# Expert part on 256-slot tiles, with stationary weights in one fixed place and gate and up in alternating halves

## The chip, the cores and the metric

The kernel runs on one core of a Trainium2 chip. The metric is device time in microseconds of one execution, with the median of three runs as the kernel's time. The trace is of one further execution, and its own time stands beside its span below.

## The reference, cut to what matters

8 x 1024 = 8192 tokens of 256 numbers are normalised (`xn`). One branch is a diagonal linear recurrence over time between two 256 x 256 products. The other is a router with two of eight experts for each token, each expert a gated network of width 512. The result is `x + s * silu(y)`.

```
logits = xn @ Wr + br;  w, idx = top_k(logits, 2);  w = softmax(w)
gate = einsum('bsh,ehi->besi', x, W1);  up = einsum('bsh,ehi->besi', x, W3)
h = silu(gate) * up
y = einsum('besi,eih->besh', h, W2)          # then the sum over the two experts chosen, by w
```

## The kernel before

**Stages.** First the tokens are normalised and stored as rows in DRAM (`xn_rows`), the router's choices are made and each of the 16384 (token, expert) pairs gets a slot in a list sorted by expert. The list is cut into tiles of slots that belong to one expert each. Then comes the expert part, one tile after the other: fetch the tile's rows by index, multiply, and store the results by index (`y_rows`). Meanwhile VectorE also runs the recurrence's scans, one on each of the first 32 tiles. Last, the results are read back, mixed and added to x.

**Tiles.** A tile is 128 slots. There are 2 * 64 + 8 = 136 of them (`SLOT_TILES`), whatever the router chooses, since every expert's list is padded.

**High and low parts.** Every product is done in a fast format of fewer bits, in three terms: high part by high part, high by low, low by high. So ScalarE copies each operand into that format (`xh`, `hh`, `W_sb`) and VectorE subtracts the copy from the original (`xl`, `hl`, the low half of `W_sb`). On TensorE the helper `three` issues the three terms of a product, lines L1066 and L1070.

**One tile on TensorE** (`expert_step` there, software pipelined): gate of tile i+1 (6 matmuls of 512 columns), four transposes of tile i's h (L1119), up of tile i+1 (6 of 512), two transposes of the rows of tile i+2 (L1088), and the down product of tile i (12 of 256 columns). In gate and up the tokens are the stationary operand and the weights stream past, so h comes out with the tokens on the partitions and has to be transposed before the down product.

**ScalarE on the same tile:** look whether tile i is the first of its expert (`split_high_next`, a table entry read into a register and a branch), copy `hh` of tile i (L600), `silu` of tile i+1 (L584), `xh` of tile i+2 (L580), copy the down product to `y_sb` (L610). VectorE: `hl` (L838), `xl` (L811), silu(gate) * up (L816). GpSimd gathers rows (L398), scatters results (L406) and makes the low parts of W1 and W3 (L384).

**Weights** have two places in `W_sb`. While one expert is worked on, the next one's parts are written to the other place, and tables (`tile_woff`, `tile_expert`, `tile_first`) tell each engine where to read.

**What sets the order.** Each engine runs its own program in the order written. Engines wait for each other by semaphores that only count up. Nothing reorders the instructions of ScalarE or VectorE, so what stands behind a wait there waits too.

Of the kernel before, what the change touches and what calls it, by code (L numbers as in the profile page):

```python
# [23 lines left out]
P = 128  # L24
BATCH, SEQ, D = 8, 1024, 256
# [11 lines left out]
SLOT_TILES = 2 * TILES + E  # L37
# [4 lines left out]
LO_AT, W_SET = W_COLS, 2 * W_COLS  # L42
CT_DVE = 2
PIECE = W_COLS // 3
# [3 lines left out]
XG_RING, Y_RING, OH_RING, YY_RING = 4, 4, 8, 4  # L48
# [14 lines left out]
def build(nc, x, log_A, B_w, B_b, C_w, C_b, Wr, br, W1, W3, W2, out):  # L63
# [11 lines left out]
    with ctx:  # L75
# [12 lines left out]
        tile_expert = sb("tile_expert", [P, SLOT_TILES], i32)  # L88
        tile_woff = sb("tile_woff", [P, SLOT_TILES], i32)
        tile_first = sb("tile_first", [P, SLOT_TILES], i32)  # L90
# [6 lines left out]
        with ExitStack() as head:  # L97
# [12 lines left out]
            minus_val = sb("minus_val", [P, 1], f32, head)  # L110
        with ExitStack() as mid:
            raw = sb("raw", [P, W_COLS], f32, mid)
            W_sb = sb("W_sb", [P, 2 * W_SET], f32r, mid)
            xg = sb("xg", [P, XG_RING, D], f32, mid)
            xh = sb("xh", [P, KD * P], f32r, mid)
            xl = sb("xl", [P, KD * P], f32r, mid)
            hbuf = sb("hbuf", [P, I], f32, mid)
            hh = sb("hh", [P, KI * P], f32r, mid)
            hl = sb("hl", [P, KI * P], f32r, mid)
            y_sb = sb("y_sb", [P, Y_RING, D], f32, mid)  # L120
            gi_ring = sb("gi_ring", [P, XG_RING], i32, mid)
            si_ring = sb("si_ring", [P, Y_RING], i32, mid)
# [33 lines left out]
        zero_bf = late(SLOT_TILES // 2, bf16)  # L156
# [18 lines left out]
        pool_t, pool_u, pool_v = (tab[0][:, n * SLOT_TILES:(n + 1) * SLOT_TILES] for n in range(3))  # L175
# [6 lines left out]
        ps_gate, ps_up, ps_xT, ps_hT, ps_y = bank[0], bank[1], bank[2], bank[3], (bank[4], bank[5])  # L182
# [23 lines left out]
        raw_loaded, w_high, w_ready = sem("raw_loaded"), sem("w_high"), sem("w_ready")  # L206
        w2_high, w2_ready = sem("w2_high"), sem("w2_ready")
        gi_ready, si_ready = sem("gi_ready"), sem("si_ready")
# [3 lines left out]
        hT_psum, hh_ready, hl_ready = sem("hT_psum"), sem("hh_ready"), sem("hl_ready")  # L212
# [24 lines left out]
        def _(eng):  # L237
# [19 lines left out]
            W1_v = W1.rearrange("e (k p) i -> p e k i", p=P)  # L257
            W3_v = W3.rearrange("e (k p) i -> p e k i", p=P)
            W2_v = W2.rearrange("e (k p) d -> p e k d", p=P)

            def load_weights(e):
                for at, n, w, src in ((0, KD, I, W1_v), (W3_AT, KD, I, W3_v), (W2_AT, KI, D, W2_v)):
                    eng.dma_start(raw[:, at:at + n * w].rearrange("p (k i) -> p k i", k=n),
                                  src[:, bass.ds(e, 1), :, :].rearrange("p a k i -> p (a k) i")).then_inc(raw_loaded, 16)

            eng.wait_ge(bx_psum, 2 * 3)
            load_weights(0)
            with eng.Fori(1, E) as e:
                eng.wait_ge(w_ready, e)
                eng.wait_ge(w2_ready, e)  # L270
                load_weights(e)


            eng.wait_ge(w_ready, E)
            eng.wait_ge(w2_ready, E)
# [12 lines left out]
            eng.wait_ge(tile_done, SLOT_TILES)  # L288
            for q in range(Y_RING):
                eng.wait_ge(y_stored[q], 16 * SLOT_TILES // Y_RING)  # L290
# [20 lines left out]
        def _(eng):  # L311
# [13 lines left out]
            eng.memset(zero_bf, 0.0)  # L325
# [38 lines left out]
            eng.tensor_scalar(pool_v, iota_f, starts[:, 1:2], None, ALU.is_ge)  # L364
            link(eng.tensor_scalar(pool_t, iota_f, starts[:, 1:2], None, ALU.is_ge))
            for e in range(2, E):
                link(eng.tensor_scalar(pool_u, iota_f, starts[:, e:e + 1], None, ALU.is_ge))
                eng.tensor_tensor(pool_v, pool_v, pool_u, ALU.add if e % 2 else ALU.subtract)
                link(eng.tensor_tensor(pool_t, pool_t, pool_u, ALU.add))
            eng.tensor_scalar(tile_woff[:, :], pool_v, float(W_SET), None, ALU.mult)  # L370
            link(eng.tensor_copy(tile_expert[:, :], pool_t))
            link(eng.tensor_scalar(pool_t, iota_f, starts[:, 0:1], None, ALU.is_equal))
            for e in range(1, E - 1):
                link(eng.tensor_scalar(pool_u, iota_f, starts[:, e:e + 1], None, ALU.is_equal))
                link(eng.tensor_tensor(pool_t, pool_t, pool_u, ALU.add))
            eng.tensor_copy(tile_first[:, :], pool_t).then_inc(tiles_ready, 1)


            def split_low(e, w):

                for n in range(2):
                    wait_apart(eng, w_high, e * 2 + n + 1)
                    at = w + n * PIECE
                    last = eng.tensor_tensor(W_sb[:, bass.ds(at + LO_AT, PIECE)], raw[:, n * PIECE:(n + 1) * PIECE],  # L384
                                             W_sb[:, bass.ds(at, PIECE)].bitcast(f32), ALU.subtract)
                last.then_inc(w_ready, 1)

            def split_low_next(i):
                first = eng.value_load(tile_first[0:1, bass.ds(i, 1)], min_val=0, max_val=1)
                with eng.If(first > 0):  # L390
                    e = eng.value_load(tile_expert[0:1, bass.ds(i, 1)], min_val=0, max_val=E - 2)
                    w = eng.value_load(tile_woff[0:1, bass.ds(i, 1)], min_val=0, max_val=W_SET)
                    split_low(e + 1, W_SET - w)

            def gather(i, r):
                eng.tensor_copy(gi_ring[:, r:r + 1], gather_idx[:, bass.ds(i, 1)]).then_inc(gi_ready, 1)  # L396
                wait_apart(eng, gi_ready, i + 1)
                eng.indirect_dma_start(out=xg[:, r, :], out_offset=None, in_=xn_rows,  # L398
                                       in_offset=bass.IndirectOffsetOnAxis(ap=gi_ring[:, r:r + 1], axis=0))\
                   .then_inc(xg_loaded[r], 16)  # L400

            def scatter(i, r):
                eng.tensor_copy(si_ring[:, r:r + 1], scatter_idx[:, bass.ds(i, 1)]).then_inc(si_ready, 1)
                wait_apart(eng, si_ready, i + 1)
                wait_apart(eng, y_ready, i + 1)
                eng.indirect_dma_start(out=y_rows, out_offset=bass.IndirectOffsetOnAxis(ap=si_ring[:, r:r + 1], axis=0),  # L406
                                       in_=y_sb[:, r, :], in_offset=None, bounds_check=2 * T - 1, oob_is_err=False)\
                   .then_inc(y_stored[r], 16)
# [5 lines left out]
            for i in range(XG_RING):  # L414
                gather(i, i)
            for i in range(XG_RING):
                wait_apart(eng, xT_psum, i + 1)
                gather(i + XG_RING, i)
                if i == 0:
                    split_low(1, W_SET)  # L420
                else:
                    split_low_next(i)
# [770 lines left out]
```

## Time and profile before

| | |
|---|---|
| median of 3 runs | 928.48 us (927.62 to 929.33) |
| the profiled execution | 927.39 us, span 925.7 us |
| TensorE matmul busy | 859.3 us, 4860 matmuls |
| expert part, by TensorE's rows | 158.09 to 844.79 us |
| mean granted TensorE clock | 0.982 of full speed |

The span is from the first to the last instruction. Busy time of pipelined matmuls overlaps, so the pace of TensorE is read from starts: the start of a group of matmuls, less the start of the group before it, divided by their number.

### The profile page before, as it was taken

The page shows a single profiled execution, that of the slowest core. Times are in us where ns is not written, and L with a number is a line of the kernel's source. Part 1 is how long each engine was busy: PE and PEld are TensorE (multiplying, and loading weights), DVE is VectorE, ACT ScalarE, POOL GpSimd, SP SyncE. Part 2 cuts the span into 40 slices and gives each one's busy share as a digit, 9 for nine tenths or more (in the row PEclk, how much of TensorE's full clock was granted, in tenths as well). Part 3 has the DMA queues.
Part 4 walks back from the last instruction along what each step waited for, and adds up shares of the span by engine and source line. Part 5 has one row for each costly group of instructions (what it writes and reads, how often), then busy time and mean ns, then how long its engine had stood idle before and what let it go on. Part 6 is the DMA issues. An engine that isn't in the chain of part 4 may idle for free.

```text
span 925.7 us, 22168 instructions
## 1 busy us (share of the span) xinstructions
PE 859.3 (93%) x4860; PEld 701.9 (76%) x4861; DVE 474.1 (51%) x1072; ACT 385.9 (42%) x820; POOL 427.0 (46%) x692
## 2 busy tenths in 40 slices
PE   4899994999999989999999999999999999998796
PEld 3444442888878878888888888888888888886685
DVE  6848995755565633333333433333433333332997
ACT  4754673433343423333433433343444333332442
POOL 3312603665666665545465654445555554541000
PEclk9999997999999989999999999999999999999899
DMA  8942002311131131111131221111131111112997
GB/s 252 327 160 69 0 0 92 102 52 56 52 107 57 49 113 57 51 57 53 54 108 62 98 70 52 56 55 52 50 119 47 57 57 57 51 44 89 363 384 255
DMA packets 65402, 89.94 MB, mean 97 GB/s; under 512 B 7262, under 2 KB 52835, under 8 KB 65380
## 3 DMA queue, kind: packets, MB, share of 16 engines
q1 hardware_dynamic: 51092, 54.80, 17.6%
q0 software_dynamic: 13056, 34.62, 11.6%
q10 hardware_dynamic: 1232, 0.28, 0.2%
q8 instruction: 7, 0.11, 0.1%
q14 instruction: 15, 0.12, 0.0%
HBM read 56.12 MB, written 34.60 MB: 98 GB/s over the span
## 4 chain that ended last, share of the span: by engine, by line
PE 74%; issue 9%; DVE 5%; DMA 5%; POOL 3%; POOLq 1%; ACT 1%; ACTq 1%; DVEq 0%; SPq 0%
PE bank L1066 36%; PE bank L1070 18%; PE bank L1165 5%; PE bank L1119 5%; PE bank L1006 3%; PE bank L1088 3%; DMA x_sb<-L_attn_x 2%; DMA xg<-xn_rows,gi_ring 1%; DMA yy<-y_rows 1%; POOL W_sb L384 1%; PE bank L968 1%; PE bank L1161 1%; DVE h_sb L775 1%; PE bank L1046 1%; DVE stats L652 1%
## 5 line engine op out<-in xcount | busy, mean ns | idle before, releaser
L1066 PE MATMUL bank<-W_sb,xh 128*128 x1088 | 310.0, 407 | 2.4 <-DVE xl L811 2.3
L838 DVE TENSOR_TENSOR hl<-bank,hh 128x512 fp32r<-128x512 f32 x136 | 94.0, 691 | 283.4 <-ACT hh L600 266.2
L406 POOL DMA_INDIRECT y_rows<-y_sb,si_ring x136 | 142.6, 1049 | 187.9 <-ACT y_sb L610 115.7
L1066 PEld LDWEIGHTS bank<-W_sb,xh 128*128 128x128 f32 x1088 | 187.2, 191 | 27.0 <-issue 3.5
L398 POOL DMA_INDIRECT xg<-xn_rows,gi_ring x136 | 149.3, 1098 | 113.0 <-POOL gi_ring L396 98.9
L1066 PE MATMUL bank<-W_sb,hh 128*128 x1088 | 164.1, 293 | 9.4 <-ACT hh L600 9.4
L1070 PE MATMUL bank<-W_sb,xl 128*128 x544 | 169.8, 393 | 0.0
L600 ACT ACTIVATE hh<-bank 128x512 fp32r<-128x512 f32 x136 | 81.1, 596 | 187.7 <-PE bank L1119 172.1
L1066 PEld LDWEIGHTS bank<-W_sb,hh 128*128 128x128 f32 x1088 | 139.4, 190 | 11.5 <-issue 11.1
L1070 PEld LDWEIGHTS bank<-W_sb,xl 128*128 128x128 f32 x544 | 102.7, 189 | 24.1
L610 ACT ACTIVATE y_sb<-bank 128x256 f32<-128x256 f32 x136 | 52.3, 384 | 145.1 <-PE bank L1070 136.4
L811 DVE TENSOR_TENSOR xl<-bank,xh 128x256 fp32r<-128x256 f32 x136 | 57.7, 425 | 101.1 <-ACT xh L580 52.9
L816 DVE TENSOR_TENSOR hbuf<-hbuf,bank 128x512 f32<-128x512 f32 x136 | 92.1, 677 | 5.4 <-PE bank L1070 5.3
L1070 PE MATMUL bank<-W_sb,hl 128*128 x544 | 87.9, 284 | 0.0
L580 ACT ACTIVATE xh<-bank 128x256 fp32r<-128x256 f32 x136 | 52.2, 384 | 81.1 <-PE bank L1088 74.9
L584 ACT ACTIVATE hbuf<-bank 128x512 f32<-128x512 f32 x136 | 80.7, 593 | 2.4 <-PE bank L1070 2.4
L1119 PE MATMUL bank<-ident,hbuf 128*128 128x128 f32 x544 | 81.3, 272 | 0.0
L1119 PEld LDWEIGHTS bank<-ident,hbuf 128*128 128x128 f32 x544 | 67.6, 140 | 17.9
L1070 PEld LDWEIGHTS bank<-W_sb,hl 128*128 128x128 f32 x544 | 75.1, 192 | 0.1
L1088 PE MATMUL bank<-ident,xg 128*128 128x128 f32 x272 | 52.6, 275 | 18.5 <-DMA xg<-xn_rows,gi_ring 18.5
L1088 PEld LDWEIGHTS bank<-ident,xg 128*128 128x128 f32 x272 | 37.6, 140 | 37.5 <-DMA xg<-xn_rows,gi_ring 20.4
L1006 PE MATMUL bank<-xnT,BwT 128*128 128x512 f32 (+1 forms) x128 | 62.9, 610 | 1.1 <-issue 1.1
(172 smaller groups left out, 826.4 us busy)
## 6 DMA issues: line engine op xcount, KB each, us to landing
yy<-y_rows SPq DMA_DIRECT2D x32, 512.0 KB, 7.9
raw<-L_ffn_W SPq DMA_DIRECT2D x24, 512.0 KB
x_sb<-L_attn_x SPq DMA_DIRECT2D x16, 512.0 KB, 4.9
xn_rows<-scratch SPq DMA_DIRECT2D x16, 512.0 KB, 3.9
out<-x_sb SPq DMA_DIRECT2D x16, 512.0 KB, 7.6
xg<-xn_rows,gi_ring POOLq DMA_INDIRECT x136
y_rows<-y_sb,si_ring POOLq DMA_INDIRECT x136
h_sb<-L_attn_B_w ACTq DMA_DIRECT2D x1, 256.0 KB, 4.2
```

What stands on the lines that cost most here:

```text
L398: eng.indirect_dma_start(out=xg[:, r, :], out_offset=None, in_=xn_rows, in_offset=bass.IndirectOffsetOnAxis(ap=gi_ring[:, r:r + 1], axis=0))\
L406: eng.indirect_dma_start(out=y_rows, out_offset=bass.IndirectOffsetOnAxis(ap=si_ring[:, r:r + 1], axis=0), in_=y_sb[:, r, :], in_offset=No ...
L584: eng.activation(hbuf[:, :], ps_gate[:, :], ACT.Silu).then_inc(silu_ready, 1)
L600: eng.activation(hh[:, :], ps_hT[:, :], ACT.Copy).then_inc(hh_ready, 1)
L811: eng.tensor_tensor(xl[:, :], ps_xT[:, 0:KD * P], xh[:, :].bitcast(f32), ALU.subtract).then_inc(xl_ready, 1)
L816: eng.tensor_tensor(hbuf[:, :], hbuf[:, :], ps_up[:, :], ALU.mult).then_inc(h_ready, 1)
L838: eng.tensor_tensor(hl[:, :], ps_hT[:, :], hh[:, :].bitcast(f32), ALU.subtract).then_inc(hl_ready, 1)
L1006: last = eng.matmul(bank[2 * q + m][:, :], BwT[:, k, m * P:(m + 1) * P], xnT[:, bass.ds(c, 1), k, :].rearrange("p a c -> p (a c)"), start= ...
L1066: eng.matmul(o, a_high[:, k * P:(k + 1) * P], W(part, k), start=k == 0 and part == 0, stop=False)
L1070: last = eng.matmul(o, a_low[:, k * P:(k + 1) * P], W(0, k), start=False, stop=k == blocks - 1)
L1088: last = eng.transpose(ps_xT[:, k * P:(k + 1) * P], xg[:, r, k * P:(k + 1) * P], ident[:, :])
L1119: last = eng.transpose(ps_hT[:, k * P:(k + 1) * P], hbuf[:, k * P:(k + 1) * P], ident[:, :])
```

## The change

Tiles of 256 slots (`TW`), 71 of them (`EXP_TILES`), each gathered and scattered in two halves of 128. `gate_up` works with the weights as the stationary operand, 128 columns at a time, and 256 tokens streaming past. So h comes out already transposed, and the transposes of h are gone. Gate and up have two PSUM banks each, filled in the order gate 0, up 0, gate 1, up 1. A 512-column half of `h` is worked on as soon as it is there.

The weights have one place. ScalarE and VectorE overwrite W1 and W3 between two tiles (`next_x`) and W2 ahead of `hh` of the first tile of an expert (`expert_step`). GpSimd no longer makes low parts. The tables that were read by TensorE and GpSimd are gone, ScalarE and VectorE read `tile_first` twice for each tile. `y_sb` has two places of 256 slots where it had four of 128.

```diff
-SLOT_TILES = 2 * TILES + E
+TW = 2 * P
+EXP_TILES = 2 * T // TW + E - 1
+SLOT_TILES = EXP_TILES * TW // P
...
-LO_AT, W_SET = W_COLS, 2 * W_COLS
+W_PARTS = ((0, KD * I), (W3_AT, KD * I), (W2_AT, KI * D))
+LO_AT = W_COLS
...
-XG_RING, Y_RING, OH_RING, YY_RING = 4, 4, 8, 4
+XG_RING, Y_RING, OH_RING, YY_RING = 4, 2, 8, 4
...
+            W_sb = sb("W_sb", [P, 2 * W_COLS], f32r, mid)
+            xg = sb("xg", [P, XG_RING, 2, D], f32, mid)
+            xh = sb("xh", [P, KD * TW], f32r, mid)
+            xl = sb("xl", [P, KD * TW], f32r, mid)
+            hbuf = sb("hbuf", [P, 2, KI * TW], f32, mid)
+            hh = sb("hh", [P, KI * TW], f32r, mid)
+            hl = sb("hl", [P, KI * TW], f32r, mid)
+            y_sb = sb("y_sb", [P, Y_RING, 2, D], f32, mid)
...
-        ps_gate, ps_up, ps_xT, ps_hT, ps_y = bank[0], bank[1], bank[2], bank[3], (bank[4], bank[5])
+        ps_gate, ps_up, ps_xT, ps_y = (bank[0], bank[1]), (bank[2], bank[3]), bank[4], bank[5]
...
+            for e in range(E):
+                for n, (at, cols) in enumerate(W_PARTS):
+                    if e:
+                        eng.wait_ge(w_low[n], e)
+                    k = W_v[n].shape[2]
+                    eng.dma_start(raw[:, at:at + cols].rearrange("p (k i) -> p k i", k=k), W_v[n][:, e, :, :]).then_inc(raw_loaded[n], 16)
...
+            def gather(i):
+                for t in range(2):
+                    eng.indirect_dma_start(out=xg[:, i % XG_RING, t, :], out_offset=None, in_=xn_rows,
+                                           in_offset=bass.IndirectOffsetOnAxis(ap=gather_idx[:, 2 * i + t:2 * i + t + 1], axis=0))\
+                       .then_inc(xg_loaded[i % XG_RING], 16)
...
+            for i in range(EXP_TILES):
+                if i + XG_RING < EXP_TILES:
                     wait_apart(eng, xT_psum, i + 1)
+                    gather(i + XG_RING)
+                scatter(i)
...
+            def high(n):
+                at, cols = W_PARTS[n]
+                eng.activation(W_sb[:, at:at + cols], raw[:, at:at + cols], ACT.Copy).then_inc(w_high[n], 1)
...
+            def high_next(i, n, first):
                 with eng.If(first > 0):
+                    e = eng.value_load(tile_expert[0:1, bass.ds(i, 1)], min_val=1, max_val=E - 1)
+                    eng.wait_ge(raw_loaded[n], e * 16 + 16)
+                    high(n)
...
+            def keep_y(i, r, stored):
+                if stored is not None:
+                    eng.wait_ge(y_stored[r], stored)
+                eng.activation(y_sb[:, r, :, :], ps_y[:, :].rearrange("p (t d) -> p t d", t=2), ACT.Copy).then_inc(y_ready, 1)
+            def next_x(i):
+                first = is_first(i)
+                high_next(i, 0, first)
+                x_high(i)
+                high_next(i, 1, first)
...
+            def expert_step(i, r, stored=None, y=True, gate=True, xT=True):
+                if y:
+                    eng.wait_ge(tile_done, i)
+                    high_next(i, 2, is_first(i))
+                for n in range(2):
+                    eng.wait_ge(h_ready, 2 * i + (n + 1))
+                    eng.activation(hh[:, n * 512:(n + 1) * 512], hbuf[:, r, n * 512:(n + 1) * 512], ACT.Copy).then_inc(hh_ready, 1)
+                if gate:
+                    silu(i + 1, 1 - r, 0)
+                else:
                     keep_C()
+                if y:
+                    keep_y(i - 1, 1 - r, stored)
                 if gate:
+                    silu(i + 1, 1 - r, 1)
                 if xT:
...
+            def low(n):
+                at, cols = W_PARTS[n]
+                eng.tensor_tensor(W_sb[:, LO_AT + at:LO_AT + at + cols], raw[:, at:at + cols],
+                                  W_sb[:, at:at + cols].bitcast(f32), ALU.subtract).then_inc(w_low[n], 1)
...
+            def mul_up(i, r, n):
+                eng.wait_ge(silu_ready, 2 * i + (n + 1))
+                eng.wait_ge(up_psum, 2 * i + (n + 1))
+                half = hbuf[:, r, n * 512:(n + 1) * 512]
+                eng.tensor_tensor(half, half, ps_up[n][:, :], ALU.mult).then_inc(h_ready, 1)
...
+            def expert_step(i, r, w2=True, gate=True, xT=True):
+                if w2:
+                    low_next(i, 2, is_first(i))
+                for n in range(2):
+                    cols = slice(n * 512, (n + 1) * 512)
+                    eng.wait_ge(hh_ready, 2 * i + (n + 1))
+                    eng.tensor_tensor(hl[:, cols], hbuf[:, r, cols], hh[:, cols].bitcast(f32), ALU.subtract).then_inc(hl_ready, 1)
+                if gate:
+                    for n in range(2):
+                        mul_up(i + 1, 1 - r, n)
...
+            def product(o, w_at, done, half):
+                for m in range(2 * half, 2 * half + 2):
+                    part = o[m // 2][:, m % 2 * TW:(m % 2 + 1) * TW]
+                    for k in range(KD):
+                        at = w_at + k * I + m * P
+                        high, low = W_sb[:, at:at + P], W_sb[:, LO_AT + at:LO_AT + at + P]
+                        x_h, x_l = xh[:, k * TW:(k + 1) * TW], xl[:, k * TW:(k + 1) * TW]
+                        eng.matmul(part, high, x_h, start=k == 0, stop=False)
+                        eng.matmul(part, low, x_h, start=False, stop=False)
+                        last = eng.matmul(part, high, x_l, start=False, stop=k == KD - 1)
+                    if m % 2:
+                        last.then_inc(done, 1)
+            def gate_up(i, first=False):
                 eng.wait_ge(xl_ready, i + 1)
+                for half in range(2):
+                    if not first:
+                        eng.wait_ge(silu_ready, 2 * i + (half - 1))
+                    product(ps_gate, 0, gate_psum, half)
+                    if not first:
+                        eng.wait_ge(h_ready, 2 * i + (half - 1))
+                        eng.wait_ge(hl_ready, 2 * i - 1)
+                    product(ps_up, W3_AT, up_psum, half)
+            def down(i, first=False):
+                eng.wait_ge(hl_ready, 2 * i + 2)
+                if not first:
+                    eng.wait_ge(y_ready, i)
+                for t in range(2):
+                    o = ps_y[:, t * D:(t + 1) * D]
+                    for k in range(KI):
+                        at = W2_AT + k * D
+                        high, low = W_sb[:, at:at + D], W_sb[:, LO_AT + at:LO_AT + at + D]
+                        h_h, h_l = (h[:, k * TW + t * P:k * TW + (t + 1) * P] for h in (hh, hl))
+                        eng.matmul(o, h_h, high, start=k == 0, stop=False)
+                        eng.matmul(o, h_h, low, start=False, stop=False)
+                        last = eng.matmul(o, h_l, high, start=False, stop=k == KI - 1)
+                last.then_inc(tile_done, 1)
...
+            with loop(eng, 1, EXP_TILES - 2, XG_RING) as i0:
                 for n in range(XG_RING):
+                    i = i0 + n
+                    gate_up(i + 1)
+                    transpose_x((n + 3) % XG_RING, i0 * 8 - 8 + (32 if n == 0 else 64))
+                    down(i)
```

**TensorE, in the loop over the expert tiles.** In this and the next excerpt bank0 and bank1 take gate and up, bank2 the transposed rows, bank3 the transposed h, bank5 the down product. Before:

```order
L1066 ISA [waits xl_ready]
L1066 MATMUL bank0<-W_sb,xh 128x512
...
L1119 MATMUL bank3<-ident,hbuf 128x128 [waits hl_ready,h_ready]
L1119 MATMUL bank3<-ident,hbuf 128x128 x3
...
L1066 MATMUL bank1<-W_sb,xh 128x512
...
L1088 MATMUL bank2<-ident,xg 128x128 [waits xg_loaded3]
...
L1066 ISA [waits y_ready,hh_ready]
L1066 MATMUL bank5<-W_sb,hh 128x256
```

The same stretch of the change, where banks 0 and 1 are the halves of gate, 2 and 3 those of up, 4 the rows and 5 the down product:

```order
L1066 ISA [waits xl_ready]
L1056 MATMUL bank0<-xh,W_sb 128x256 [waits silu_ready]
...
L1056 MATMUL bank2<-xh,W_sb 128x256 [waits hl_ready,h_ready]
...
L1056 MATMUL bank1<-xh,W_sb 128x256 [waits silu_ready]
...
L1056 MATMUL bank3<-xh,W_sb 128x256 [waits hl_ready,h_ready]
...
L1045 MATMUL bank4<-ident,xg 128x128 [waits xg_loaded3]
L1045 MATMUL bank4<-ident,xg 128x128 x3
L1074 ISA
L1083 MATMUL bank5<-W_sb,hh 128x256 [waits y_ready,hl_ready]
```

The wait for `hl_ready` stood before the transposes and before the last third of the down product; now it stands before the first half of up, 12 matmuls into the tile, for the first half of the previous tile's `hl`.

**ScalarE, in the loop over the expert tiles.** Before, from the end of one tile to `hh` of the next:

```order
L610 ACTIVATE y_sb<-bank 128x256 [waits y_stored2,tile_done]
L559 ISA
L559 TENSOR_LOAD tile_first
L559 ISA x2
L560 COMPARE_AND_BRANCH
...
L600 ACTIVATE hh<-bank 128x512 [waits hT_psum]
L584 ACTIVATE hbuf<-bank 128x512 [waits gate_psum]
```

The change:

```order
L508 ISA [waits tile_done]
L508 TENSOR_LOAD tile_first
L508 ISA x2
L512 COMPARE_AND_BRANCH
...
L566 ACTIVATE hh<-hbuf 128x512 [waits h_ready]
L565 REGISTER_ALU
L566 ACTIVATE hh<-hbuf 128x512 [waits h_ready]
L534 ISA
L535 ACTIVATE hbuf<-bank 128x512 [waits gate_psum]
L539 ISA
L540 ACTIVATE y_sb<-bank 128x512 [waits y_stored0]
```

Before, the copy of `y_sb` waited for the down product (`tile_done`) and the table was read behind it; now the reading of the table itself waits for `tile_done`, and both copies of `hh` stand behind the branch.

## Rows read from the trace of the kernel before

**Rows 1.** The page, part 1: busy time of the engines

```profile
PE 859.3 (93%) x4860; PEld 701.9 (76%) x4861; DVE 474.1 (51%) x1072; ACT 385.9 (42%) x820; POOL 427.0 (46%) x692
```

**Rows 2.** Timeline of TensorE over one tile: start us, length us, engine, line, count

```profile
505.42 1.09 PE L1066 MATMUL bank<-W_sb,xh 128*128 x4
506.35 0.62 PE L1070 MATMUL bank<-W_sb,xl 128*128 x2
506.81 0.60 PE L1119 MATMUL bank<-ident,hbuf 128*128 128x128 f32 x4
507.17 1.17 PE L1066 MATMUL bank<-W_sb,xh 128*128 x4
508.17 0.62 PE L1070 MATMUL bank<-W_sb,xl 128*128 x2
508.63 0.38 PE L1088 MATMUL bank<-ident,xg 128*128 128x128 f32 x2
508.76 1.19 PE L1066 MATMUL bank<-W_sb,hh 128*128 x8
509.79 0.64 PE L1070 MATMUL bank<-W_sb,hl 128*128 x4
510.27 1.09 PE L1066 MATMUL bank<-W_sb,xh 128*128 x4
```

**Rows 3.** Timeline of ScalarE and VectorE over the same tile

```profile
505.62 0.38 ACT L610 ACTIVATE y_sb<-bank 128x256 f32<-128x256 f32 x1 [1.04 <-PE bank L1070]
507.45 0.60 ACT L600 ACTIVATE hh<-bank 128x512 fp32r<-128x512 f32 x1 [1.44 <-PE bank L1119]
508.08 0.69 DVE L838 TENSOR_TENSOR hl<-bank,hh 128x512 fp32r<-128x512 f32 x1 [2.45 <-ACT hh L600]
```

**Rows 4.** Timeline at the first two tiles

```profile
158.09 1.22 PE L1066 MATMUL bank<-W_sb,xh 128*128 x2 [1.12 <-DVE xl L811]
163.72 0.42 DVE L811 TENSOR_TENSOR xl<-bank,xh 128x256 fp32r<-128x256 f32 x1
164.38 0.72 PE L1066 MATMUL bank<-W_sb,xh 128*128 x2 [1.16 <-DVE xl L811]
```

**Rows 5.** Chain that ended last, from the last tile into the tail

```profile
844.31 0.48 PE bank L1070 x4
844.82 0.39 ACT y_sb L610
846.09 2.09 DMA y_rows<-y_sb,si_ring
```

**Rows 6.** Chain that ended last, around the last tile (ACTq: ScalarE's sequencer)

```profile
841.27 0.28 ACT y_sb L610
...
841.77 0.34 issue
...
842.16 0.13 issue
842.29 0.60 ACT hh L600
```

**Rows 7.** Timeline at a change of expert, ScalarE and VectorE

```profile
257.51 0.39 ACT L610 ACTIVATE y_sb<-bank 128x256 f32<-128x256 f32 x1 [1.05 <-PE bank L1070]
259.65 2.00 ACT L549 ACTIVATE W_sb<-raw 128x1024 f32 x2 [1.75 <-issue]
260.42 1.23 DVE L824 TENSOR_TENSOR W_sb<-raw,W_sb 128x1024 f32 x1 [0.24 <-DVE W_sb L822]
```

**Rows 8.** Three windows: us, busy us (count) by engine, PEclk, DMA share, GB/s

```profile
158.10:162.20 4.10, 4.10 (x10) 3.24 (x11) 0.00 (x0) 1.19 (x2) 2.13 (x3) 0.50 0.41 130
...
329.40:336.20 6.80, 4.82 (x30) 3.90 (x28) 1.71 (x3) 1.86 (x4) 4.09 (x6) 1.00 0.59 201
336.30:343.10 6.80, 4.90 (x19) 4.50 (x20) 1.02 (x2) 0.77 (x2) 3.81 (x7) 0.50 0.34 121
```

**Rows 9.** Timeline of TensorE just ahead of the slow window

```profile
338.20 0.69 PE L1088 MATMUL bank<-ident,xg 128*128 128x128 f32 x2 [3.99 <-DMA xg<-xn_rows,gi_ring]
```

More of the change, by code:

```diff
@@ L363, in _ @@
             eng.wait_ge(edges_psum, 1)
[L364 to L376, printed above, removed]
@@ L379, in split_low @@
[L379 to L393, printed above, removed]
@@ new lines, in _ @@
+            for table, part, test in ((tile_expert, pool_t, ALU.is_ge), (tile_first, pool_v, ALU.is_equal)):
+                link(eng.tensor_scalar(part, tile_no, starts[:, 1:2], None, test))
+                for e in range(2, E):
+                    link(eng.tensor_scalar(pool_u, tile_no, starts[:, e:e + 1], None, test))
+                    link(eng.tensor_tensor(part, part, pool_u, ALU.add))
+                eng.tensor_copy(table[:, :], part).then_inc(tiles_ready, 1)
+            def gather(i):
[3 more added lines that the diff above has]
+                       .then_inc(xg_loaded[i % XG_RING], 16)
@@ L612, in _ @@
[L612 to L622 removed]
+                    next_x(i + 2)
@@ new lines, in _ @@
+            x_high(0)
+            for n in range(2):
+                silu(0, 0, n)
+            next_x(1)
+            expert_step(0, 0, y=False)
+            for i in range(1, 3):
+                expert_step(i, i % 2)
+            with loop(eng, 3, EXP_TILES - 2, 2) as i0:
+                for n in range(2):
+                    expert_step(i0 + n, (n + 1) % 2, i0 * 16 - 16)
+            last = EXP_TILES - 1
+            expert_step(last - 1, 1, 32 * (last // 2 - 1), xT=False)
+            expert_step(last, 0, 32 * (last // 2 - 1), gate=False, xT=False)
@@ L852, in _ @@
+            for n in range(2):
+                eng.wait_ge(w_high[n], 1)
+                low(n)
+            x_low(0)
+            eng.wait_ge(w_high[2], 1)
+            low(2)
+            for n in range(2):
+                mul_up(0, 0, n)
+            next_x(1)
             eng.wait_ge(A_ready, 1)
@@ L1055, in _ @@
                     make_bx(s * 2 + (BX_BEFORE + q), q, True, between=some_pairs)
-            eng.matmul(ps_val[:, 0:SLOT_TILES], zero_bf[:, 0:P], zero_bf, start=False, stop=True).then_inc(table_psum, 1)
-            def three(o, a_high, a_low, w_at, w, width, blocks, after_high=None):
-                def W(part, k):
-                    return W_sb[:, bass.ds(w + (part * LO_AT + w_at + k * width), width)]
-                for k in range(blocks):
-                    for part in range(2):
-                        eng.matmul(o, a_high[:, k * P:(k + 1) * P], W(part, k), start=k == 0 and part == 0, stop=False)
-                if after_high is not None:
-                    after_high()
-                for k in range(blocks):
-                    last = eng.matmul(o, a_low[:, k * P:(k + 1) * P], W(0, k), start=False, stop=k == blocks - 1)
-                return last
@@ L1074, in _ @@
[L1074 to L1085 removed]
+            eng.matmul(ps_val[:, 0:SLOT_TILES], zero_bf[:, 0:P], zero_bf[:, :], start=False, stop=True).then_inc(table_psum, 1)
@@ L1154, in _ @@
+            gate_up(EXP_TILES - 1)
+            down(EXP_TILES - 2)
+            transpose_C()
+            down(EXP_TILES - 1)
             eng.wait_ge(scan_done, 4 * BATCH)
```

285 lines of the change are left out of this document (73 added, 212 removed).

## The prediction

> **What bounds the kernel now.** I read the page's first part first. TensorE's matmuls are busy for 93% of the span, every other engine for about half of it or less [rows 1]. So I went to TensorE's timeline in an undisturbed stretch of the expert part. The reader is to see there that each group starts before the one before it has ended, with no idle time in brackets, and that the pattern comes back after 510.27 - 505.42 = 4.85 us [rows 2]. In this part TensorE waits for nobody, and the other engines wait for it: ScalarE 1.44 us ahead of `hh` and VectorE 2.45 us ahead of `hl` [rows 3]. 136 tiles at 4.85 us are 659.6 us. The expert part runs from 158.09 [rows 4] to the end of the last down product, 844.31 + 0.48 = 844.79 [rows 5], which is 686.7 us. The other 27.1 us are stalls at the start, at changes of expert and at the end.
>
> **Prices on TensorE.** From starts [rows 2]: six 512-column matmuls in 506.81 - 505.42 = 1.39 us, 0.232 each. Four of 256 columns in 510.27 - 509.79 = 0.48 us, 0.12 each. What is left of the tile is for six transposes: 4.85 - 12 x 0.232 - 12 x 0.12 = 0.63 us, 0.105 each. 512 columns cost a little less than twice 256, so cutting gate and up into 256-column pieces costs something.
>
> **TensorE's work after.** A tile of 256 slots has 24 matmuls for gate, 24 for up and 24 for down, all of 256 columns, and four transposes of x: 72 x 0.12 + 4 x 0.105 = 9.06 us. Two tiles of before are 9.70. 71 tiles make 643.3 us, which is 16.3 us less than 659.6. The transposes of h alone were 4 x 136 x 0.105 = 57 us; 12 x (2 x 0.12 - 0.232) x 142 = 14 us go to the narrower matmuls, and the rest to padding, 142 halves where there were 136 tiles.
> The Trainium skill's page "TensorE: Matmul & The Clock Gate", section "Back-to-back issue gap", gives an isolated gap of columns / 2.4 + 2.5 ns, which is 109 ns at 256 columns. By it the work would be 71 x 72 x 0.011 = 56 us less. This trace has 0.12 at the full clock and a weight load ahead of every matmul, as the change has, so I take the row.
>
> **The wait that is added.** Before, `hh` of a tile was made from PSUM while up of the next tile ran, and `hl` was needed only for the last third of the down product. Now take the first matmul of gate of tile i+1 as zero. The matmuls before it are the down product of tile i-1. The first half of up of tile i+1 waits for the first half of `hl` of tile i. That one waits for `hh` of tile i. And `hh` stands on ScalarE behind the wait for the down product of tile i-1 and behind a table entry and a branch, since the copies go into the one buffer that this product reads. The chain, piece by piece:
> - Release of ScalarE by the end of the down product: gate's first group starts at 505.42 [rows 2] and `y_sb`, which waits for that same end, at 505.62 [rows 3]: 0.20 us.
> - Table entry, branch, start of `hh`. Before, this lay under the wait for the transposes. At the last tile it was bare, because the transposes had ended: 842.29 - 841.27 = 1.02 us, with 0.34 of unexplained issue time in it [rows 6]. Without that it is 0.68. These are the two bounds, and I take 0.85, between them.
> - `hh` of 512 columns 0.60, hop 508.08 - 507.45 - 0.60 = 0.03, `hl` 0.69 [rows 3]. Their source is now SBUF, not PSUM; I take the same durations.
> - From VectorE's end to the first matmul: 164.38 - 163.72 - 0.42 = 0.24 us [rows 4]. After an idle TensorE the second matmul comes late: two take 0.72 us [rows 4], one about 0.39 of it, a gap of 0.33 where 0.23 is usual. That adds 0.10.
> The chain is 0.20 + 0.85 + 0.60 + 0.03 + 0.69 + 0.24 = 2.61 us. What covers it is the first half of gate, 12 x 0.12 = 1.44 us. **TensorE stands still 2.61 - 1.44 + 0.10 = 1.27 us in every tile.** Tiles 2 to 70 have it: 69 x 1.27 = 87.6 us.
> Behind the waiting ScalarE stand silu of the first half of gate and `y_sb`. They come at about 2.8 us and later and nobody needs them before the second half of gate and the next down product, so they cost nothing. VectorE has the scan of the first 32 tiles in the time after `xl`, when it is idle. GpSimd has two gathers and two scatters in 10.3 us and loses its other work, the gathers run four tiles ahead: nothing.
>
> **Changes of expert.** Seven of them. W1 and W3 are overwritten while the second half of up, the transposes and the down product run (1.44 + 0.42 + 2.88 = 4.74 us). The path of that tile is a release, two table entries, a ScalarE copy of 1.0 us, a VectorE subtraction of 1.23 and `xl`: 0.20 + 0.85 + 0.6 + 1.0 + 0.03 + 1.23 + 0.69 = 4.6 us, prices as below. Just hidden, and if it weren't, a few tenths each. W2 isn't hidden, since it is overwritten ahead of `hh` on the chain above. It adds a second table entry, about 0.6 us (three entries and a wait took 259.65 - 257.51 = 2.14 us, one took 1.02 [rows 6, 7]), a copy of 1.0, a hop and the 1.23 us subtraction [rows 7], while 0.63 of `hh` falls under it: 2.1 us, 14.7 in all. The weights themselves arrive long before.
>
> **Start and end.** The first two tiles' gate came right after a long idle time, and until 162.2 the granted clock was 0.50 [rows 8], TensorE's 1.2 GHz, at which 256 columns take 0.213 us and not 0.12. The change starts there as well: some 3.7 us at that pace lose 1.7 us. Tile 1's rows wait for `xh` and `xl` with nothing beside them, 0.20 + 0.60 + 0.03 + 0.69 + 0.24 = 1.75 us. The last down product needs both halves of `hl` and is covered by four transposes only: 2.61 + 0.6 for the second half + 0.1 - 0.42 = 2.9 us. With the seven changes of expert these are 21.05 us, which take the place of the 27.1. Ahead of the first gate `xh` and `xl` are 512 columns wide, +0.4. Behind the last product `y_sb` is 0.2 longer and a second scatter is issued ahead of the 2.09 us landing [rows 5]. A scatter's preparation took 846.09 - 844.82 - 0.39 = 0.88 us and the issue itself up to as much again, so 0.9 to 1.8, and I take 1.4: +1.6 in all.
>
> **The sum** is made against the profiled execution's own 927.39 us: 927.4 - 16.3 - 27.1 + 87.6 + 21.05 + 0.4 + 1.6 = 994.7. The runs' median is 1.1 above the profiled execution, so I say 995. The bounds: the table entry at 0.68 or 1.02 is -12 or +12 us, a pace of 0.119 or 0.123 us (eight matmuls of `hh` and four of `hl`, 510.27 - 508.76 = 1.51 us, give 0.126 with the switch from the transposes in it) is -5 or +15, the changes of expert at half or one and a half times their price -7 or +7. The forecast's own range is 968 to 1018.
>
> **The rivals.**
> - *The wait is hidden* (the other side). If `hl` of the first half is there when the first half of gate ends, nothing but the saving is left: 994.7 - 87.6 = 907. It decides at (927.4 - 907) / 69 = 0.30 us of stall in a tile; the chain would have to be 0.97 us shorter than its rows. For it: the order of the operations on either side could let ScalarE look up its table early. Against it: the wait stands ahead of the look-up in the program, and `hh` and `hl` alone with their hops are 1.76 us. Chance 4%.
> - *The look-up is cheap.* The chain with nothing for it, 1.76 us, leaves 0.42 us of stall: 907 + 29 = 936. Against it [rows 6]. Chance 6% for 935 to 965.
> - *The clock falls at changes of expert.* The stall there is 1.3 + 2.1 = 3.4 us. Before, a gap of 3.99 us ahead of the transposes at 338.20 [rows 9] went with a granted clock of 0.50 for 6.8 us, where the window before had 1.00 [rows 8]. At 0.213 us for 0.12, 6.8 us lose 3.0, and seven of them 21: 1016. Chance 15%.
> The Trainium skill has this on the same page, section "HAM oscillation — how this bites in real kernels": idle gaps of TensorE bring its clock down to half, and each burst then starts slow. The trace agrees at one gap.
> - *The narrow matmuls get faster.* Before, most of them read their address from a register, now all addresses are fixed. If nothing were left but 256 columns at 2.4 GHz, 0.107 us, it would be 71 x 72 x 0.013 = 66 us less, 929. Against it: the four `hl` matmuls from which I have 0.12 read no register of their own [rows 2]. Chance 3%.
> With the skill's 0.109 from above it would be 995 - 56 = 939.
>
> **How the numbers follow.** The forecast has 72%. The predicted time is its 995. The range 962 to 1018 leaves out the hidden wait, the cheap look-up, the fast matmuls and a part of the clock's case. About 0.2% is what a measurement of this kernel can tell from no change. Slower: 72 + 6 + 15 + 3 = 96%, less 1 for a mix of small stalls: 95%. Within 0.2%: 1%. Faster: 4%.
>
> **What would show it.** In the trace after, TensorE's timeline should show a gap of about 1.3 us once per tile between the first half of gate and the first half of up, with `hl` on VectorE as its releaser, and a tile every 10.3 us. Just before, `hh` should start about 1.0 us after the last down matmul. At the first tile of an expert the gap should be about 3.4 us. 72 matmuls at 0.12 us between the gaps show the pace right. No gap there, or one ended by something else, or a tile of 9.1 us, would prove me wrong. So would a granted clock of 0.5 in the middle of the expert part.

## The result, and the profile after

The changed kernel takes 1000.58 us (998.62 to 1001.43), the kernel before 928.11 us (927.62 to 929.33), four runs each. The ratio is 1.0776, with a 95% interval of 1.0756 to 1.0795: 7.8% slower. The profiled execution took 1000.72 us, of which the span is 999.0, at a mean granted clock of 0.973. The prediction was 995, with a range of 962 to 1018.

The page's first part, after: busy time, share of the span and instructions of each engine.

```profile
PE 865.4 (87%) x6176; PEld 781.6 (78%) x6176; DVE 481.6 (48%) x1025; ACT 378.5 (38%) x710; POOL 314.0 (31%) x409
```

Against [rows 1], TensorE is busy for 87% of a longer span and no longer for 93% of a shorter one, so it now waits for something. GpSimd has lost a quarter of its busy time, but none of TensorE's waits below ends with GpSimd. TensorE's timeline in the middle of the expert part shows where it waits (start, us, idle time before in brackets):

```profile
506.62 0.28 PE L1085 MATMUL bank<-W_sb,hl 128*128 128x256 f32 x1
506.74 0.28 PE L1056 MATMUL bank<-xh,W_sb 128*128 128x256 f32 x1
...
508.06 0.28 PE L1058 MATMUL bank<-xl,W_sb 128*128 128x256 f32 x1
509.22 0.35 PE L1056 MATMUL bank<-xh,W_sb 128*128 128x256 f32 x1 [0.89 <-DVE hl L817]
509.42 0.28 PE L1057 MATMUL bank<-xh,W_sb 128*128 128x256 f32 x1
```

The last matmul of a down product starts at 506.62, the twelve of the first half of gate follow from 506.74, 0.12 us apart, and then the first matmul of up starts 509.22 - 508.06 = 1.16 us after the last of gate, where 0.12 is the pace: it is 1.04 us late. (The idle time in brackets is shorter, since it counts from the end of the matmul before. "Late" below always means from start to start, less 0.12.) The next one is again late, 0.20 us instead of 0.12. In [rows 2] no group had an idle time ahead of it. The chain that ended last, at the same place (ACTq is ScalarE's sequencer):

```profile
506.78 0.13 PE bank L1085
...
507.00 0.28 ACTq L508
...
507.31 0.15 ACTq L508
...
507.72 0.64 ACT hh L566
...
508.38 0.70 DVE hl L817
509.09 0.14 issue
509.22 0.35 PE bank L1056
```

This is the chain that the prediction added up: down product ends, ScalarE reads the table, `hh`, `hl`, up. In the next tile ScalarE's loop branch stands in it too, and up starts 1.26 us after the matmul before it, 1.14 us late. The mean of the two is 1.1. The waits of TensorE from 160 to 925 us (idle us in total, times, longest):

```profile
PE bank L1056 <- DVE hl L817: 77.6, 69, 3.1
PE bank L1056 <- DVE xl L795: 4.3, 8, 1.5
PE bank L1083 <- ACT y_sb L540: 3.7, 1, 3.7
```

69 waits for `hl`, one for each of the tiles 2 to 70. Seven of the 69 are the long ones at changes of expert. The chain at the first of those:

```profile
268.30 0.14 PE bank L1085
...
269.81 1.06 ACT W_sb L505
...
270.90 1.10 DVE W_sb L780
...
272.05 0.69 DVE hl L817
272.88 0.55 PE bank L1056
273.43 0.21 PE bank L1057
```

Both copies of W2, ScalarE's high part and VectorE's low part, stand ahead of `hl`. The matmuls behind the gap are 0.21 us apart. The windows around that gap, around another change of expert and at the last down product (us, busy us and count for TensorE's matmuls, its weight loads, VectorE, ScalarE and GpSimd, then the granted clock, DMA share, GB/s):

```profile
269.00:272.70 3.70, 0.85 (x8) 0.65 (x6) 1.80 (x3) 2.89 (x5) 0.00 (x0) 0.99 0.00 0
272.70:276.10 3.40, 3.22 (x15) 3.25 (x16) 0.85 (x3) 0.18 (x1) 2.00 (x2) 0.50 0.56 192
276.10:279.50 3.40, 3.40 (x31) 3.40 (x31) 1.02 (x2) 0.62 (x2) 1.98 (x3) 1.00 0.18 48
337.50:344.30 6.80, 5.68 (x26) 5.71 (x27) 2.26 (x4) 1.30 (x4) 3.85 (x4) 0.50 0.33 106
914.40:917.80 3.40, 3.40 (x18) 3.40 (x17) 0.00 (x0) 0.00 (x0) 1.97 (x2) 0.50 0.02 0
```

The granted clock fell from 0.99 to 0.50, TensorE's 1.2 GHz, as the gap ended, and came back to 1.00, its 2.4 GHz, 3.4 us later. The third window has 31 matmuls where the second has 15. It was so at all seven changes of expert, six times for 3.4 us and once for 6.8, and once more at the last product. The fall came between 1.1 us before the end of the gap and 0.6 us behind it. The end of the expert part, in the chain:

```profile
909.43 0.14 PE bank L1085
...
910.29 1.15 ACT hh L566 x2
...
911.91 0.72 ACT Cb_rows L555 x2
912.63 0.48 ACT CwT L557
913.10 0.49 ACT y_sb L540
...
913.73 0.36 PE bank L1083
```

The last down product waits here not for `hl` but for `y_sb` of the tile before, which stands on ScalarE behind the copies of C.

### The profile page after: what moved, and what is told of

Same layout as the page of the kernel before. It is cut to its first block, busy times and chain, and to the rows that moved or that the text cites. A ratio compares the mean times of both kernels' runs of the same rounds, so it can differ in the third digit from the quotient of the medians.

```text
span 999.0 us, 19348 instructions
## 1 busy us (share of the span) xinstructions
PE 865.4 (87%) x6176; PEld 781.6 (78%) x6176; DVE 481.6 (48%) x1025; ACT 378.5 (38%) x710; POOL 314.0 (31%) x409
## 4 chain that ended last, share of the span: by engine, by line
PE 69%; DVE 9%; issue 7%; ACT 6%; ACTq 4%; DMA 3%; DVEq 1%; POOL 1%; SPq 0%; POOLq 0%
PE bank L1056 12%; PE bank L1057 11%; PE bank L1058 11%; PE bank L1085 7%; PE bank L1083 7%; PE bank L1084 7%; PE bank L1125 5%; DVE hl L817 5%; PE bank L988 5%; ACT hh L566 4%; ACTq L508 3%; PE bank L1045 3%; DMA x_sb<-L_attn_x 2%; DVE W_sb L780 1%; ACT W_sb L505 1%
## 5 line engine op out<-in xcount | busy, mean ns | idle before, releaser
L1056 PE MATMUL bank<-xh,W_sb 128*128 128x256 f32 x1136 | 333.5, 294 | 83.4 <-DVE hl L817 77.6
L1057 PE MATMUL bank<-xh,W_sb 128*128 128x256 f32 x1136 | 327.0, 288 | 0.0
L1058 PE MATMUL bank<-xl,W_sb 128*128 128x256 f32 x1136 | 326.4, 287 | 0.0
L1056 PEld LDWEIGHTS bank<-xh,W_sb 128*128 128x128 f32 x1136 | 223.3, 197 | 97.4 <-issue 95.6
L376 POOL DMA_INDIRECT y_rows<-y_sb,scatter_idx x142 | 143.3, 1009 | 448.3 <-ACT y_sb L540 402.0
L1057 PEld LDWEIGHTS bank<-xh,W_sb 128*128 128x128 f32 x1136 | 223.9, 197 | 0.0
L1058 PEld LDWEIGHTS bank<-xl,W_sb 128*128 128x128 f32 x1136 | 223.6, 197 | 0.0
L1083 PE MATMUL bank<-W_sb,hh 128*128 128x256 f32 x568 | 167.0, 294 | 3.7 <-ACT y_sb L540 3.7
L369 POOL DMA_INDIRECT xg<-xn_rows,gather_idx x142 | 140.2, 987 | 89.2 <-DVE scatter_idx L775 45.9
L1085 PE MATMUL bank<-W_sb,hl 128*128 128x256 f32 x568 | 161.3, 284 | 0.0
L1084 PE MATMUL bank<-W_sb,hh 128*128 128x256 f32 x568 | 161.1, 284 | 0.0
L817 DVE TENSOR_TENSOR hl<-hbuf,hh 128x512 fp32r<-128x512 f32 x142 | 91.7, 687 | 134.4 <-ACT hh L566 134.0
L566 ACT ACTIVATE hh<-hbuf 128x512 fp32r<-128x512 f32 x142 | 81.6, 621 | 185.8 <-PE bank L1085 182.4
```

The costliest lines, as they stand in the source:

```text
L369: eng.indirect_dma_start(out=xg[:, i % XG_RING, t, :], out_offset=None, in_=xn_rows, in_offset=bass.IndirectOffsetOnAxis(ap=gather_idx[:, ...
L566: eng.activation(hh[:, n * 512:(n + 1) * 512], hbuf[:, r, n * 512:(n + 1) * 512], ACT.Copy).then_inc(hh_ready, 1)
L817: eng.tensor_tensor(hl[:, cols], hbuf[:, r, cols], hh[:, cols].bitcast(f32), ALU.subtract).then_inc(hl_ready, 1)
L1056: eng.matmul(part, high, x_h, start=k == 0, stop=False)
L1057: eng.matmul(part, low, x_h, start=False, stop=False)
L1058: last = eng.matmul(part, high, x_l, start=False, stop=k == KD - 1)
```

## The experiments

All have the changed kernel's matmuls, except that two add matmuls which do nothing useful. Each is timed beside the kernel before on the same chip. The kernel before took 928.11 us beside the changed kernel and 929.24 to 929.3 us beside the experiments, so a difference between an experiment and the changed kernel is good to about 1 us. Theory A is the chain: the time lost is the length of what stands between the end of the down product and up, less the cover. Its rival B is that the time is TensorE's own, in the many narrow matmuls, so that a shorter chain would change little. C concerns the clock: that it falls because of the long gap at a change of expert, and not because of the ordinary gaps or the rewriting of W1 and W3.

**e1: the table entry is read while ScalarE waits for the down product.**

```diff
                 if y:
-                    eng.wait_ge(tile_done, i)
-                    high_next(i, 2, is_first(i))
+                    first = is_first(i)
+                    wait_apart(eng, tile_done, i)
+                    high_next(i, 2, first)
```

> Only ScalarE's order is changed: the table entry for W2 is read ahead of the wait for the down product; the wait stays ahead of the branch and of hh. The chain theory (TensorE waits each tile for release, look-up, hh, hl): in the trace of the change, 0.59 us of the chain are the read and its register work, and they leave it. The gap of about 1.1 us ahead of the first half of up falls to about 0.6, 69 x 0.55 = 38 us less: 1000.6 to about 963. The rival that hl is only the last to be counted and something else (PSUM banks, silu of the half) holds up: no change, within 2 us of 1000.6.

Measured: 962.75 us (961.0 to 963.95), ratio 1.0358 [1.0336, 1.038]; 37.8 us less than the changed kernel. The chain now, and the waits:

```profile
306.78 0.14 PE bank L1086
...
307.18 0.64 ACT hh L567
307.85 0.70 DVE hl L818
...
308.69 0.36 PE bank L1057
```

```profile
PE bank L1057 <- DVE hl L818: 43.7, 65, 2.6
```

From the down product's last matmul to the start of `hh` it is 0.40 us instead of 0.94. Up is 0.56 us late in an undisturbed tile instead of 1.10. In total the waits for `hl` are 77.6 - 43.7 = 33.9 us shorter. The rest is about what the clock gives back, which fell at four changes of expert here and not at seven. A holds, and 0.54 us is the price of reading the table entry behind the wait; the branch itself still stands there.

**e2: two places for `hh` and `hl`.** Then neither has to wait for the down product, except the copy of W2, which waits inside its branch.

```diff
-            hh = sb("hh", [P, KI * TW], f32r, mid)
-            hl = sb("hl", [P, KI * TW], f32r, mid)
+            hh = sb("hh", [P, 2, KI * TW], f32r, mid)
+            hl = sb("hl", [P, 2, KI * TW], f32r, mid)
...
                     e = eng.value_load(tile_expert[0:1, bass.ds(i, 1)], min_val=1, max_val=E - 1)
+                    if done:
+                        eng.wait_ge(tile_done, i)
...
                 if y:
-                    eng.wait_ge(tile_done, i)
-                    high_next(i, 2, is_first(i))
+                    high_next(i, 2, is_first(i), done=True)
...
                 if y:
+                    eng.wait_ge(tile_done, i)
                     keep_y(i - 1, 1 - r, stored)
```

> hh and hl have two places each, so that the copies of tile i need not wait for the down product of tile i-1; TensorE's wait for hl stays where it is, W2 is still overwritten ahead of hh at the first tile of an expert. The chain theory: both copies then run while the down product before them runs, the gap of about 1.1 us goes from all ordinary tiles, 62 x 1.18 = 73 us, and the seven gaps of 3.3 us at changes of expert stay: 1000.6 to about 927. If the wait's cause were hl's place in TensorE's order alone (some other operand late): much less than 73.

Measured: 915.89 us (912.13 to 922.64), ratio 0.9859 [0.9804, 0.9914]. A second place for these two buffers turns the kernel that was 7.8% slower into one that is 1.4% faster than before. TensorE's waits for `hl`:

```profile
PE bank L1058 <- DVE hl L819: 16.0, 10, 1.9
```

Ten instead of 69: the ordinary tile has no gap. The time is 11 us below what was expected. At a change of expert up is 1.9 to 2.0 us late and not 3.2, since the look-ups are done before the down product ends, and the clock fell at three of the seven changes. That count is of one execution: the four runs differ by 10 us, and the slowest has the lowest mean granted clock (0.975) and the fastest the highest (0.987).

**e3: W2 is copied behind `hh` and `hl`.** One place for `hh` and `hl` as in the change; the down product additionally waits for `h_ready, 2 * i + 3`, so that W2 is in place: VectorE makes that half of `h` after it has subtracted the high part of W2. TensorE shows no wait at that point.

```diff
                 if y:
                     eng.wait_ge(tile_done, i)
-                    high_next(i, 2, is_first(i))
+                    first = is_first(i)
+                    if not gate:
+                        high_next(i, 2, first)
                 for n in range(2):
...
+                if y and gate:
+                    high_next(i, 2, first)
```

VectorE's `low_next(i, 2, ...)` moves in the same way.

> One place for hh and hl as in the change, but W2's high and low parts are written behind hh and hl of the expert's first tile, and the down product waits for the next tile's first half of h to be sure of them. The theory that W2's overwriting is 2.1 us of the 3.3 us gap and that this gap is what lowers the clock: the seven gaps fall to about 1.2 us, 15 us, and the granted clock stays at 1.00 between the first tile and the last, 12 us: 1000.6 to about 974. If the clock fell for another reason (the seven W1 and W3 rewrites, or the regular gaps): 985, with the windows of 0.50 still there.

Measured: 964.83 us (964.12 to 966.24), ratio 1.0377 [1.036, 1.0394]; 35.8 us less than the changed kernel, 9 less than expected. TensorE's waits for `hl`:

```profile
PE bank L1062 <- DVE hl L821: 52.9, 65, 1.2
```

None is longer than 1.2 us: the long gaps at changes of expert are gone, and between the first tile and the last the granted clock never fell (the clock is the third number from the end):

```profile
160.00:840.00 680.00, 624.68 (x5096) 611.61 (x5095) 286.13 (x389) 243.24 (x424) 261.30 (x263) 1.00 0.20 64
```

The waits for `hl` are 24.7 us shorter, where the expectation had 15 for the seven long gaps. The other 9 or 10 us are in the ordinary gap, in which up is now 0.91 us late and not 1.10, because the branch stands behind `hh`. So this run doesn't measure the changes of expert alone. For C it is clear: W1 and W3 are rewritten as before and the ordinary gaps are there, but without the long gap the clock stays up.

**e4: e2 and e3 together.**

> Both edits: two places for hh and hl, and W2 written behind them. If the two stalls are independent and nothing else appears in their place, 1000.6 - 73 - 27 - 7 (the ordinary 1.1 us in the seven changes) = about 894, which is the saving of the change on TensorE with its waits taken away, and faster than the kernel before by 34 us. If a new wait takes their place (W1 and W3 at changes of expert are the next), 895 to 910.

Measured: 899.64 us (898.19 to 900.45), ratio 0.9678 [0.9659, 0.9697]. This is 30 us less than the kernel before beside it (929.3), and 101 us less than the changed kernel. TensorE's waits up to the tail:

```profile
PE bank L1062 <- DVE xl L799: 3.5, 6, 1.5
PE bank L1062 <- DVE hl L821: 3.5, 3, 1.2
PE bank L1091 <- ACT y_sb L542: 1.3, 1, 1.3
```

ScalarE's timeline at the place where it waited before:

```profile
507.12 0.60 ACT L533 ACTIVATE xh<-bank 128x512 fp32r<-128x512 f32 x1 [1.28 <-PE bank L1051]
507.73 1.15 ACT L567 ACTIVATE hh<-hbuf 128x512 fp32r<-128x512 f32 x2
```

`hh` follows right behind `xh`, under the down product. In the middle of the expert part the first matmuls of gate start at 500.72, 509.79 and 518.87: a tile takes 9.07 us, which is TensorE's own work.

The time is 5.6 us above what was expected. In the first 32 tiles a scan of 1.21 us can stand ahead of `hl` on VectorE, and at three changes of expert up was 1.32 us late for it:

```profile
250.11 1.21 DVE h_sb L850
251.32 0.59 DVE hl L821
...
252.05 0.36 PE bank L1062
```

This is not new. In the changed kernel up was 1.32 us late at the same three tiles, with the scan ahead of `hl` as well:

```profile
258.62 0.90 DVE h_sb L844
...
259.76 0.68 DVE hl L817
...
260.57 0.36 PE bank L1056
```

The expectation had counted 1.18 us saved there too, and nothing was: 3.5 us. At the other four changes the same tile had been only 0.37 to 0.45 us late in the changed kernel and is still 0.2 us late, so there it had counted some 0.9 us too much each, 3.7 us. Together this is a little more than the 5.6; what gave the rest back stays open.

**e5 and e6: nine more matmuls ahead of the first half of up,** of x with x into an unused bank, in the changed kernel (e5) and in e4 (e6). Their results are used by nobody.

```diff
+                    if not first and half == 0:
+                        for _ in range(9):
+                            eng.matmul(bank[6][:, 0:TW], xh[:, 0:P], xl[:, 0:TW], start=True, stop=True)
                     if not first:
                         eng.wait_ge(h_ready, 2 * i + (half - 1))
```

> The change with nine more 256-column matmuls in every tile, between the first half of gate and the first half of up, into a bank that nobody reads; they are work for nothing, 9 x 0.12 = 1.08 us a tile. Theory (TensorE stands still 1.1 us there, whatever it does meanwhile, because the chain over ScalarE and VectorE starts at the end of the down product): the first 1.08 us of the gap are filled and the ordinary tiles take as long as before, and the gaps at changes of expert are 2.2 us of idle time and not 3.3, so the clock falls there less often: 1000.6 less 0 to 8, about 996. Rival (the gap is a fixed cost of TensorE at that place, or the tile is bound by TensorE's own work): 70 x 1.08 = 76 us more, 1076.

> The control of the run before: the same nine matmuls for nothing in the kernel with two places for hh and hl and W2 written late, which has no gap there. Theory: they are paid in full, 70 x 1.08 = 76 us, less the few us of gaps that are left: 899.6 to about 973.

Measured: e5 998.42 us (996.42 to 999.62), ratio 1.0743 [1.0723, 1.0762]; e6 972.91 us (972.19 to 973.23), ratio 1.0462 [1.0444, 1.048]. 630 matmuls more cost nothing in the changed kernel as a whole (998.42 against 1000.58) and 73.3 us in e4, 0.116 us each. That separates A from B: in the changed kernel this much of TensorE's time is empty. An undisturbed tile takes 10.19 and 10.28 us in turn with them and without them. They are not free everywhere: by the profiled executions they cost 4 to 5 us in tiles where the gap is short or absent (the second tile, the tiles ahead of a change of expert), and the clock, at 0.50 for 10.2 us and not for 30.6 up to the last product, gives back some 9. In e5 nine waits for `hl` are left of 69:

```profile
PE bank L1056 <- DVE hl L817: 13.2, 9, 2.0
```

**e7: e4 with the copies of C behind `y_sb` of the last tile but one.** `keep_C()` moves behind `keep_y(i - 1, 1 - r, stored)`.

> The kernel with both edits, and in the last step ScalarE copies the down product of the last tile but one to y_sb before, and not after, its four copies of C. Theory: the last down product waits for that copy, which stood behind the copies of C; the gap of 1.4 us ahead of the last down product goes, 1 to 1.4 us: 899.6 to about 898.4. Rival (the copies of C are needed early by the last stage): no change or later.

Measured: 899.85 us (899.4 to 900.3), ratio 0.9677 [0.966, 0.9693]: the same as e4. The chain shows `y_sb` right at the end of the product before:

```profile
812.30 0.14 PE bank L1093
...
812.46 0.60 ACT y_sb L542
...
813.20 0.36 PE bank L1091
```

The matmul starts 0.90 us after the last one of the product before instead of 1.70 (813.30 - 811.60 in e4). So 0.8 us are gained in place, but they don't come out in the time. In the two profiled executions the stream of tiles before it was 1.6 us longer in e7, and what follows the last down product was 1.3 us longer. Half of that is the last transfer, which landed in 7.56 us instead of 6.91:

```profile
822.77 7.56 DMA yy<-y_rows
```

The other half is the clock, which was at 0.50 until 839.1 us and not until 837.2, so that the same eight matmuls of the last stage took 2.37 us instead of 1.73. The expectation's rival is ruled out: the chain after the last product has no copy of C in it. The expectation was missed all the same. A gain of 0.8 us is smaller than what these runs differ by, 0.9 us in e7 and 2.3 in e4; whether the edit is worth it in the time stays open.

## Why the prediction was right, and where its terms were off

The direction, the mechanism and the place were right, and the time came 6.0 us above the 994.7 that the sum gave for the profiled execution.

- **TensorE's work after (9.06 us for a tile).** Right. A tile without a stall takes 9.07 us in e4, which makes +0.7 us in 71 tiles. Ten tiles in the undisturbed stretch of the changed kernel take 10.23 us each on average. The rival of faster narrow matmuls fell: they start 0.12 us apart [rows 2], with fixed addresses as with registers. An estimate by the formula for isolated matmuls in the Trainium skill's page "TensorE: Matmul & The Clock Gate", section "Back-to-back issue gap", is 0.109 us; no stretch here has it for a weight load and a 256-column matmul in turn.
- **The wait that is added (1.27 us for a tile).** Right, and a little too long. From the first matmul of gate to the first of up it is 2.48 us in one tile and 2.59 in the next (506.74 to 509.22, 516.92 to 519.51), where the sum had 2.61. Release and look-up make 0.98 and 1.08 us of it for the sum's 1.05, `hh` 0.64 for 0.60 and `hl` 0.70 for 0.69, so SBUF as their source costs about what PSUM did. The last hop is 0.14 and not 0.24. The late second start is 0.08 and not 0.10. A tile is 10.23 - 9.07 = 1.16 us longer than TensorE's work, so 69 tiles cost 7.6 us less than the 87.6 of the sum. e1, e2 and e5 show that the stall is this chain. The rivals "hidden" and "look-up is cheap" fell with it.
- **Changes of expert, W2 (2.1 us each).** Right. Up starts 3.30 to 3.39 us after the matmul before it there, so it is 3.2 us late, 2.1 more than in an ordinary tile.
- **Changes of expert, W1 and W3 ("just hidden").** Wrong by a few tenths, as the prediction allowed: the first matmul of gate is 0.52 to 0.67 us late at each of the seven. The path took VectorE's subtraction as following ScalarE's copy by a hop of 0.03. But VectorE has its own table entries to read, behind its product for the second half of `h`, and started 0.68 us after that copy had ended at 254.01 + 1.06 = 255.07 us:

```profile
254.14 0.69 DVE L808 TENSOR_TENSOR hbuf<-hbuf,bank 128x512 f32<-128x512 f32 x1 [2.19 <-PE bank L1058]
255.75 1.23 DVE L780 TENSOR_TENSOR W_sb<-raw,W_sb 128x1024 fp32r<-128x1024 f32 x1 [0.92 <-issue]
```

  In four of the seven a part comes back in the gap that follows. In the other three a scan stands ahead of `hl` there, which the prediction had put into idle time for nothing. Net about +2.5 us.
- **The last down product (2.9 us).** It started 3.9 us late, +1.0. The step took `hl` as what comes last; it was `y_sb` of the tile before, behind the copies of C.
- **Start and end (+0.4, +1.6).** The first gate came 1.8 us earlier and the end 1.9 us shorter than the sum had them.
- **The clock at changes of expert** was a rival with 15%, and not in the sum. It happened: in the seven changes and at the last product 6 x 3.4 + 6.8 + 3.4 = 30.6 us at 0.50, of which 2.0 fell into the gaps themselves. At 0.213 us for 0.12, 44% of the other 28.6 is lost, 12.6 us. The rival's 21 us had supposed 6.8 us each time, from one row [rows 8]. **This is the term that was most mis-sized:** the sum had zero for it. [Rows 9] showed a gap of 3.99 us with a fallen clock, and the prediction's own gap of 3.4 us was close to that; the chance of 15% was too low. The Trainium skill's page "TensorE: Matmul & The Clock Gate", section "HAM oscillation — how this bites in real kernels", says that idle gaps bring the clock down and that the work behind them starts slow; all eight falls here agree.

Together: 0.7 - 7.6 + 2.5 + 1.0 - 1.8 - 1.9 + 12.6 = +5.5, and the execution was 6.0 above the sum. So the time came close partly by luck: the stall, shorter than the sum had it, and the clock, which the sum left out, pulled against each other. The forecast's own range of 968 to 1018 is also not what its three bounds add up to, which is 971 to 1029.

Where did the gain of 16.3 us from the fewer transposes go? Into the stall, which is five times as large, 69 x 1.16 = 80 us. With the stall taken away and the copies of W2 late (e4) the kernel is 3.2% faster than before.

## What to carry to other kernels

When a change puts a product between a result and its use, write down what stands between the two, buffer releases and look-ups on the sequencer included, and compare it with the work that covers it: here about 2.5 us stood against 1.44, in most of 69 tiles. A second place for the buffers that carry this dependence was worth 85 us, and it costs memory only. Work that happens rarely (a weight copy at a change of expert) belongs behind the work that the next product waits for. When the saving from a removed stall is estimated, go through the tiles that differ from the ordinary one: in seven of them here most of the expected saving wasn't there.

## What the runs showed of the hardware that was not expected

- **Length of a gap and the clock.** At the seven changes of expert up was 3.2 us late in the changed kernel, and the clock fell 7 times out of 7. With 2.65 to 2.73 us it fell 4 times (e1), with 1.9 to 2.0 us 3 times (e2), with 1.5 to 2.2 us 2 times (e5). In e3 and e4 nothing between the second tile and the last down product started more than 1.4 us late, and the clock never fell there. Each count is of one execution. A fall of 3.4 us costs about 1.5 us.
- **A table entry with its branch is not free.** 0.28 us for the read, 0.15 for the move to the register, and the rest to the start of `hh`: 507.72 - 507.00 = 0.72 us on ScalarE, and 0.81 where the loop's branch stands in it, more than the 0.64 of a 512-column copy. Read ahead of the wait (e1), it costs the chain 0.54 us less.
- **The restart.** After a gap the second matmul starts 0.20 us after the first and not 0.12. The prediction had expected 0.10 us for this; the 0.08 is the mean of the ordinary tiles.
